# Choosing two nearest prototypes with the eight-largest instruction and one combined key

### What is the reference?

```python
def _L1_ffn_ref(x, prototypes, B, A, bias, temp):      # 32 prototypes, rank 16, width 128
    x2 = jnp.sum(xf * xf, axis=1, keepdims=True)
    p2 = jnp.sum(prototypes * prototypes, axis=1)
    d2 = x2 + p2[None, :] - 2.0 * (xf @ prototypes.T)
    dists = jnp.sqrt(jnp.maximum(d2, 0.0))
    t = jnp.maximum(jnp.abs(temp), 0.1)
    w = jax.nn.softmax(-dists / t, axis=1)
    topw, topi = jax.lax.top_k(w, 2)                   # ties go to the lower index
    topw = topw / jnp.sum(topw, axis=1, keepdims=True)
    for tslot in range(2):
        idx = topi[:, tslot]
        h = jnp.einsum('nri,ni->nr', B[idx], xf)
        y = jnp.einsum('nor,nr->no', A[idx], h) + bias[idx]
        out = out + topw[:, tslot:tslot + 1] * y
...
x = x + 0.5 * ffn0(ln(x));  x = x + latent_attn(ln(x));  x = x + 0.5 * ffn0(ln(x))
x = x + 0.5 * proto(ln(x)); x = x + local_attn(ln(x));   x = x + 0.5 * proto(ln(x))
```

### What was edited?

VectorE reads the cross products in PSUM itself and writes min(-(d2)/2, 0), from the halved sum of squares. The eight-largest instruction, once for each of the four token tiles, gives the two largest. Equality with the first (times 64) plus not-less than the second, times the index rank, makes one integer key, and a second round of the same instruction on the key gives the two one-hot rows. GpSimd takes both roots in one instruction. The list of ticks has 56 entries instead of 64, and the later ticks come 8 earlier; the work behind the weights is the same.

```diff
@@ -411,19 +411,23 @@
 
 
 
-    TICKS = 64
+    TICKS = 56
     LAST = 2 * NB - 1
-    WEIGH_AT, DOWN_AT, TURN_AT, BACK_AT, UP_AT = (42, 46, 47, 59), (29, 46, 50, 57), (49, 53, 58, 61), (45, 57, 61, 63), (60, 62, 62, 62)
+    WEIGH_AT, DOWN_AT, TURN_AT, BACK_AT, UP_AT = (34, 38, 39, 51), (21, 38, 42, 49), (41, 45, 50, 53), (37, 49, 53, 55), (52, 54, 54, 54)
 
     def __init__(self, nc, sb, m):
         self.nc, self.m = nc, m
         self.norm = Norm(nc, sb, m, "proto")
         t = lambda name: sb("proto_" + name, [P, NT, NPROTO])
         self.x2 = sb("proto_x2", [P, NT])
-        self.d2, self.eq, self.rest, self.key = t("d2"), t("eq"), t("rest"), t("key")
+        self.near_by, self.eq, self.rest, self.key = t("nearness"), t("equal_first"), t("in_top_two"), t("key")
         self.first, self.second, self.w = t("first"), t("second"), t("w")
-        self.dist = sb("proto_dist", [P, 2, NT])
-        self.small = sb("proto_small", [P, 10, NT])
+        self.x2_half = sb("proto_x2_half", [P, NT])
+        self.top_near = sb("proto_top_near", [P, NT, 8])
+        self.top_key = sb("proto_top_key", [P, NT, 8])
+        self.d2 = sb("proto_d2", [P, NT, 2])
+        self.dist = sb("proto_dist", [P, NT, 2])
+        self.small = sb("proto_small", [P, 4, NT])
         self.wT = sb("proto_wT", [P, P])
         self.hw = sb("proto_hw", [P, 2, NPROTO, RANK])
         self.hwT = sb("proto_hwT", [P, NR // P, L])
@@ -435,8 +439,8 @@
         self.wt_ps, self.wt_sb = s("weightsT"), s("weightsT_copied")
         self.h, self.hw_done, self.ht, self.ht_sb = s("down", NT), s("down_weighted", NT), s("downT", NT), s("downT_copied", NT)
         self.o, self.done = s("up"), s("x_added")
-        self.near = s("distances_squared")
-        self.top = Chain(nc, "proto_nearest_steps", 14)
+        self.near, self.two, self.keys = s("nearness", NT), s("two_largest", NT), s("two_largest_keys", NT)
+        self.top = Chain(nc, "proto_nearest_steps", 9)
 
     def down_bank(self, use, k):
         return self.m.main[k] if use == self.LAST else self.m.side[0]
@@ -449,22 +453,9 @@
 
     def vector(self, dve):
         nc, m, norm = self.nc, self.m, self.norm
-        d2, eq, key, first, second, small, top = self.d2, self.eq, self.key, self.first, self.second, self.small, self.top
-
-        def smallest(value, onehot, at, done, i):
-
-            v, kmax = small[:, at, :], small[:, at + 1, :]
-            dve.wait_ge(top.sem, top.step()) if i else None
-            if i == 0:
-                nc.vector.tensor_reduce(v, value, AX.X, ALU.min).then_inc(top.sem, 1)
-            elif i == 1:
-                nc.vector.tensor_tensor(eq[:, :, :], value, bc(v, 2, NPROTO), ALU.is_equal).then_inc(top.sem, 1)
-            elif i == 2:
-                nc.vector.tensor_tensor(key[:, :, :], eq[:, :, :], bc(m.rank_back[:, :], 1, NT), ALU.mult).then_inc(top.sem, 1)
-            elif i == 3:
-                nc.vector.tensor_reduce(kmax, key[:, :, :], AX.X, ALU.max).then_inc(top.sem, 1)
-            else:
-                nc.vector.tensor_tensor(onehot, key[:, :, :], bc(kmax, 2, NPROTO), ALU.is_equal).then_inc(done.sem, 1)
+        near, eq, rest, key, first, second, small, top = (self.near_by, self.eq, self.rest, self.key, self.first, self.second,
+                                                          self.small, self.top)
+        top_near, top_key = self.top_near, self.top_key
 
         def weigh(use, k):
             dve.wait_ge(self.h.sem, self.h.at(use, k + 1))
@@ -500,43 +491,65 @@
                 if t == 10 and use == self.LAST:
 
                     add(use - 1, b - 1)
-            elif 20 <= t < 25:
-                if t == 20:
-                    dve.wait_ge(self.near.sem, self.near.at(use))
-                    top.begin(use)
-                smallest(d2[:, :, :], first[:, :, :], 0, top, t - 20)
-            elif t == 25:
+            elif t == 15:
+                dve.wait_ge(self.sq.sem, self.sq.at(use))
+                top.begin(use)
+                nc.vector.tensor_scalar(self.x2_half[:, :], self.x2[:, :], 0.5, None, ALU.mult).then_inc(top.sem, 1)
+            elif t == 18:
+                dve.wait_ge(self.cross.sem, self.cross.at(use))
                 dve.wait_ge(top.sem, top.step())
-                nc.vector.scalar_tensor_tensor(self.rest[:, :, :], first[:, :, :], BIG, d2[:, :, :], ALU.mult, ALU.add).then_inc(top.sem, 1)
-            elif 26 <= t < 31:
-                if t == 26:
-                    dve.wait_ge(top.sem, top.step())
-                smallest(self.rest[:, :, :], second[:, :, :], 2, self.pair_done, t - 26)
-            elif t == 34:
+                for k in range(NT):
+                    nc.vector.tensor_scalar(near[:, k, :], m.side[1][:, k * NPROTO:(k + 1) * NPROTO], self.x2_half[:, k:k + 1], 0.0,
+                                            ALU.subtract, ALU.min).then_inc(self.near.sem, 1)
+            elif t == 19:
+                for k in range(NT):
+                    dve.wait_ge(self.near.sem, self.near.at(use, k + 1))
+                    nc.vector.max(top_near[:, k, :], near[:, k, :]).then_inc(self.two.sem, 1)
+            elif t == 20:
+                dve.wait_ge(self.two.sem, self.two.at(use, NT))
+                nc.vector.tensor_scalar(self.d2[:, :, :], top_near[:, :, 0:2], -2.0, None, ALU.mult).then_inc(top.sem, 1)
+                nc.vector.tensor_tensor(eq[:, :, :], near[:, :, :], bc(top_near[:, :, 0], 2, NPROTO), ALU.is_equal)
+                nc.vector.tensor_tensor(rest[:, :, :], near[:, :, :], bc(top_near[:, :, 1], 2, NPROTO), ALU.is_ge).then_inc(top.sem, 1)
+                top.step()
+            elif t == 21:
+                dve.wait_ge(top.sem, top.step())
+                nc.vector.scalar_tensor_tensor(rest[:, :, :], eq[:, :, :], 2.0 * NPROTO, rest[:, :, :], ALU.mult, ALU.add).then_inc(top.sem, 1)
+            elif t == 22:
+                dve.wait_ge(top.sem, top.step())
+                nc.vector.tensor_tensor(key[:, :, :], rest[:, :, :], bc(m.rank_back[:, :], 1, NT), ALU.mult).then_inc(top.sem, 1)
+            elif t == 23:
+                dve.wait_ge(top.sem, top.step())
+                for k in range(NT):
+                    nc.vector.max(top_key[:, k, :], key[:, k, :]).then_inc(self.keys.sem, 1)
+            elif t == 24:
+                dve.wait_ge(self.keys.sem, self.keys.at(use, NT))
+                nc.vector.tensor_tensor(first[:, :, :], key[:, :, :], bc(top_key[:, :, 0], 2, NPROTO), ALU.is_equal)
+                nc.vector.tensor_tensor(second[:, :, :], key[:, :, :], bc(top_key[:, :, 1], 2, NPROTO), ALU.is_equal).then_inc(self.pair_done.sem, 1)
+            elif t == 26:
                 dve.wait_ge(self.dist_done.sem, self.dist_done.at(use))
-                nc.vector.tensor_tensor(small[:, 4, :], self.dist[:, 1, :], self.dist[:, 0, :], ALU.subtract).then_inc(self.gap.sem, 1)
-            elif t == 37:
+                nc.vector.tensor_tensor(small[:, 0, :], self.dist[:, :, 1], self.dist[:, :, 0], ALU.subtract).then_inc(self.gap.sem, 1)
...
+            elif t == 55 and use != self.LAST - 1:
                 add(use, b)
         return tick
 
@@ -556,17 +569,10 @@
                     last.then_inc(self.sq.sem, 1)
             elif t == 14:
                 self.norm.scalar(act, use, self.norm_bank(use), self.xnT[:, :])
-            elif t == 18:
-                act.wait_ge(self.sq.sem, self.sq.at(use))
-                act.wait_ge(self.cross.sem, self.cross.at(use))
-                for k in range(NT):
-                    last = nc.scalar.activation(self.d2[:, k, :], m.side[1][:, k * NPROTO:(k + 1) * NPROTO], ACT.Relu,
-                                                bias=self.x2[:, k:k + 1], scale=-2.0)
-                last.then_inc(self.near.sem, 1)
-            elif t == 35:
+            elif t == 27:
                 act.wait_ge(self.gap.sem, self.gap.at(use))
-                nc.scalar.activation(self.small[:, 5, :], self.small[:, 4, :], ACT.Exp, scale=m.neg_inv_t[:, 0:1]).then_inc(self.e_done.sem, 1)
-            elif t == 44:
+                nc.scalar.activation(self.small[:, 1, :], self.small[:, 0, :], ACT.Exp, scale=m.neg_inv_t[:, 0:1]).then_inc(self.e_done.sem, 1)
+            elif t == 36:
                 act.wait_ge(self.wt_ps.sem, self.wt_ps.at(use))
                 nc.scalar.copy(self.wT[:, :], m.side[1][:, 0:P]).then_inc(self.wt_sb.sem, 1)
             elif t in self.BACK_AT:
@@ -583,11 +589,8 @@
             if t == 5:
                 self.norm.pool_rstd(pool, use)
             elif t == 22:
-                pool.wait_ge(self.top.sem, self.top.at(use, 1))
-                nc.gpsimd.tensor_tensor(self.dist[:, 0, :], self.small[:, 0, :], m.half[:, 0, :], ALU.pow)
-            elif t == 29:
-                pool.wait_ge(self.top.sem, self.top.at(use, 7))
-                nc.gpsimd.tensor_tensor(self.dist[:, 1, :], self.small[:, 2, :], m.half[:, 1, :], ALU.pow).then_inc(self.dist_done.sem, 1)
```

(22 more changed lines are left out.)

### Where does the old version spend its time?

The page is one execution under the profiler, slowest core; times in us unless marked ns, Lnnn a source line. Parts: engine busy times, 40 slices in busy tenths (PEclk is TensorE's granted clock), DMA queues, the critical chain, the costliest instruction groups (busy, mean ns, idle before and its releaser), DMA issues. The chain is left out here.

```text
span 470.9 us, 11336 instructions; the slowest of 8 cores (463.3 to 470.9 us)
## 1 busy us (share of the span) xinstructions
PE 382.8 (81%) x3659; PEld 284.7 (60%) x3659; DVE 230.2 (49%) x650; ACT 245.6 (52%) x884; POOL 161.7 (34%) x228
## 2 busy tenths in 40 slices
PE   4997558978979997997768078949889999889976
PEld 3883345646847675654556067527567787657935
DVE  2114546673564458765772734555264335443241
ACT  1224437885856786885832034645266557644121
POOL 4204105676544465667550010343031112221010
PEclk8699567999996999999999669979999999878867
DMA  6640002212153344120000000000000000000000
GB/s 155 131 155 8 0 14 76 53 41 59 34 157 113 79 163 119 30 63 3 1 1 0 1 1 2 0 3 2 1 2 3 2 1 3 2 1 1 3 22 22
DMA packets 20520, 18.01 MB, mean 38 GB/s; under 512 B 7536, under 2 KB 15536, under 8 KB 20208
## 3 DMA queue, kind: packets, MB, share of 16 engines
q1 hardware_dynamic: 17584, 13.10, 10.8%
q10 hardware_dynamic: 2880, 4.19, 2.8%
HBM read 7.32 MB, written 2.62 MB: 21 GB/s over the span
## 5 line engine op out<-in xcount | busy, mean ns | idle before, releaser
L1422 POOL TENSOR_TENSOR latent_p<-latent_p,latent_rinv 128x512 f32<-128x512 f32 (+1 forms) x96 | 83.6, 900 | 76.3 <-DVE latent_rinv L1290 76.2
L1365 ACT ACTIVATE latent_p<-bank,latent_nmax 128x128 f32<-128x128 f32 (+3 forms) x128 | 67.3, 538 | 24.8 <-DVE latent_nmax L1285 23.5
L1285 DVE TENSOR_REDUCE latent_nmax<-bank 128x1 f32<-128x384 f32 (+3 forms) x88 | 55.3, 637 | 36.5 <-PE bank L1499 36.4
L1497 PE MATMUL bank<-latent_stack,q_stack 128*128 128x128 f32 (+3 forms) x128 | 50.9, 446 | 8.2 <-DVE lat L1269 5.8
L1509 PE MATMUL bank<-ident,latent_p 128*128 128x128 f32 x320 | 45.6, 282 | 12.0 <-POOL latent_p L1422 5.3
L1881 ACT ACTIVATE local_p<-bank,local_nmax 128x65 f32<-128x65 f32 x128 | 38.8, 326 | 21.5 <-DVE local_nmax L1782 19.8
L1739 POOL TENSOR_TENSOR local_p<-local_p,local_rinv 128x256 f32<-128x256 f32 x32 | 19.8, 617 | 85.4 <-DVE local_rinv L1787 85.4
L1509 PEld LDWEIGHTS bank<-ident,latent_p 128*128 128x128 f32 x320 | 36.0, 145 | 17.3 <-issue 17.2
L1373 ACT COPY latent_pT<-bank 128x512 f32<-128x512 f32 x56 | 32.0, 591 | 18.2 <-PE bank L1509 17.7
L1497 PEld LDWEIGHTS bank<-latent_stack,q_stack 128*128 128x128 f32 x128 | 26.3, 208 | 17.8 <-issue 17.6
L363 PE MATMUL bank<-expert_w,moe_xnT 128*128 128x512 f32 x64 | 34.4, 626 | 1.9 <-DVE x_res L228 1.3
(11 more groups left out here) (233 smaller groups left out, 764.5 us busy)
## 6 DMA issues: line engine op xcount, KB each, us to landing
q_stack<-q_high SPq DMA_DIRECT2D x56, 64.0 KB, 2.0
q_stack<-q_low SPq DMA_DIRECT2D x56, 64.0 KB, 2.0
Wqk<-in_L_attn_w_qkv SPq DMA_DIRECT2D x2, 512.0 KB
products_per_g<-fold_buf ACTq DMA_DIRECT2D x1, 1024.0 KB, 5.7
rows_per_h<-products_per_g ACTq DMA_DIRECT2D x1, 1024.0 KB, 5.7
products_per_h<-fold_buf ACTq DMA_DIRECT2D x1, 1024.0 KB, 3.9
x_res<-in_L_attn_x_bld SPq DMA_DIRECT2D x2, 256.0 KB, 3.8
expert_w<-in_L_ffn_expert_w SPq DMA_DIRECT2D x1, 512.0 KB, 10.1
```

What stands on the lines that cost most here:

```text
L1285: nc.vector.tensor_reduce(self.nmax[:, u % 2, j0:j1], self.scored(u, beat), AX.X, ALU.max, negate=True).then_inc(self.mx.sem, 1)
L1365: nc.scalar.activation(self.p[:, u % self.PBUFS, j, 0:n], self.scored(u, beat)[:, j - j0, :], ACT.Exp, bias=self.nmax[:, u % 2, j:j + 1], ...
L1422: last = nc.gpsimd.tensor_tensor(pu, pu, bc(self.rinv[:, u % 4, j:j + 2], 2, end - start), ALU.mult)
L1497: nc.tensor.matmul(bank[:, j - j0, :], self.qS[:, (b * NG + g) % 2, j, qb * P:(qb + 1) * P], self.latS[:, b, 0:(qb + 1) * P], start=True, ...
```

### How long did it take before?

| | before |
|---|---|
| median of 3 runs | 473.73 us (470.76 to 511.23) |
| the profiled execution | 472.42 us, span 470.9 us on the slowest core |
| spans of the 8 cores | 463.3 to 470.9 us |
| busy: PE, DVE, ACT, POOL | 81%, 49%, 52%, 34% of the span |
| granted TensorE clock, 440 to 471 us | 0.73 |
| the same, 350 to 400 us | 1.00 |

### Faster or slower?

Change in run time: +1.3%.

The changed kernel took 478.98 us (median of 4 runs, 476.32 to 479.03) against 473.56 us before; the ratio is 1.013, with a 95% interval of 1.010 to 1.017. It is slower by 5.4 us, within 2%, and outside the range that was forecast.

The account below looks back on a forecast made before the run. The prediction took TensorE and the attention to bound most of the span, with the selection on the path only in the last use. From 472.4 us it took 1.3 and some tenths: 470.8 us, range 467.5 to 474.0.

Parts of the forecast that it names:

- The selection of the last use: Last use, alone at the end: cross products to distance gap shrink from 5.1 to 3.8 us, 1.3 us off the end.
- Four eight-largest instructions: In the new selection's stretch: 0.6 us for four on the nearness, and 0.6 us for four on the key.
- The single root: Last use: takes 1.1 us, starts some 1.4 us into the stretch, ends well before the one-hot rows.
- TensorE's down products: Last use: end at 457.31 us, transposes now begin about 457.6, so a faster selection could win little more.
- 0 to 1 us in the other uses: Three other uses: relieved ScalarE and GpSimd, and use 2's slightly earlier down products and transposes, together gain 0 to 1 us.
- VectorE's wait for the cross products: Rival, three uses: holds up the attention's row maxima about 2 us each, making 478 us; no chance of its own given.

### Why was the prediction wrong?

The forecast was 470.8 us, a little faster; the changed kernel took 478.98 us against 473.56 us. The main cause is the renumbered list of ticks, the slots into which each engine's steps of the prototype layer are put. The shorter list put the late steps of use 2 (the layer's third use on a core, woven into the second half of the local attention) ahead of the last units of that attention. These are the second down product, the second weighting and the first copy back. With the new selection kept, and only these steps and those behind them in use 2 put back to their old places, the ratio to the kernel before was 0.992 (0.988 to 0.995) instead of 1.013 (1.010 to 1.017).

- **The selection of the last use would take 3.8 us instead of 5.1.** Right: 3.66 us against 5.08. Four eight-largest instructions took 0.47 us, not the 0.6 estimated from the nearest shapes. The single root was put at 1.1 us and took 1.75 us by the trace, for 128x8 instead of 128x4; it ended at 461.90, before the last one-hot row began at 462.08, so it held nothing up. With eight empty slots put back in every use, so that all later steps had their old places, the new selection made the kernel 0.8% faster (ratio 0.992, 0.989 to 0.995).
- **TensorE's down products would be the next limit in the last use.** Not seen. The row behind it (450.62 to 457.31 us, the slowest core before) ran mostly at a granted clock of 0.50, and they took 6.69 us; in the changed kernel they took 3.68 us at full clock and ended at 461.96, 2.1 us before the weights.
- **The shorter list would bring 0 to 1 us in the other uses, since the down products and transposes of use 2 move "slightly earlier".** This is the step that failed, in sign and in size. The shift was seen, but it was priced as work on idle engines, and not as a place in an order in which every instruction waits for the one before it. A copy that waits 4.62 us for TensorE stood ahead of the exponentials of the attention's last unit, and these came 6.6 us after their row maximum instead of 1.6. At full clock the end of the attention (from its last row maximum to the end of its last output product) grew from 14.9 to 17.6 us, all of it TensorE's idle time. On four of eight cores the granted clock also fell from 1.00 (2.4 GHz) to 0.50 (1.2 GHz) there, and they took 20.2 to 21.2 us. The metric is the slowest core, so it saw those. With the late steps put back that stretch took 15.0 to 15.2 us on all cores. That it is the copy, and not the weighting or the down product moved with it, is read from the trace; no run moves the copy alone.
- **The strongest way to slower was VectorE's wait for the cross products in its own order, 2 us in each of three uses, 478 us.** The time was close, the mechanism was not it, and the price does not follow from its terms: 470.8 us and three times 2 us are 476.8. The wait is also in the kernel with the new selection and all old places, and that one was faster than before. It isn't nothing: in one use TensorE idled 0.52 us for a copy that came late behind it, and the stretch from the first to the thirteenth row maximum took 69.7 to 70.0 us there, against 68.0 to 68.2 before. The old selection, which has no such wait, took 483.6 us in the short list against 469.7 (ratio 1.029).

How much each use's list costs, in ratios: eight empty slots put back into the list of use 2 alone bring 1.6% (about 7.5 us), into that of use 1 alone (the one beside the first half of the local attention) 0.3% (about 1.4 us), into those of all uses 2.1%. That is more than the 2.8 us of idle time. Between the profiles of the changed kernel and of the one with only the late steps of use 2 put back, the mean span of the cores shrinks by 8.1 us: 4.1 us in the end of the attention, 0.8 us behind it and 3.2 us ahead of it.

Three things limit this account:

- A second stretch got longer, and putting the late steps of use 2 back does not mend it. (A row maximum is VectorE's step ahead of the exponentials of an attention unit; there are 32 on a core.) From the first to the thirteenth row maximum of the local attention the kernel before took 68.0 to 68.2 us, the changed kernel 72.1 to 73.4 us, the one with the late steps put back 72.0 to 73.4 us, the one with the old places for use 1 alone 69.8 to 72.1 us. At most 0.8 us of it is idle time of TensorE; the rest goes with 7 to 10 us more at a granted clock of 0.50, and what sets that off wasn't tried.
- The kernel before ran the end of the attention at a granted clock of 0.81 on six of eight cores in its profile, without idle time of TensorE in that stretch, and took 17.6 us there; what began it wasn't tried. So the comparison of the two profiles alone understates the loss at equal clock. The same holds the other way: that the kernel with the late steps put back is 0.8% faster than before, in spite of its longer first half, owes something, by the profiles, to the clock at which the kernel before was slow. From the last row maximum to the end of the span it took 40.8 to 41.2 us, against 41.9 us on core 0 of the kernel before and 47.4 to 48.5 us on the six cores at 0.81.
- The late steps alone gave 0.992 where the whole of use 2 gave 0.998; their intervals touch, the chips were different, and nothing settles whether the early places of the rest are worth something by themselves.

### What carries over to other kernels?

Where side work is woven into a main stage by a list of slots, its length is part of the schedule: removing steps moves every later step, and those of the work that shares the list. Before pricing that as free, write down for each engine what comes to stand ahead of what, and look for an instruction with a long wait on another engine in front of the main stage's next step. If a change shortens the list, keep the old places with empty slots first, measure, and only then move things.

### What did the runs show of the hardware?

- The eight-largest instruction on 128x32 float32 is cheap: four in a row took 0.47 us, about 0.1 us from one to the next. The four subtractions of the same shape just ahead of them, which read PSUM, took 0.73 us.
- The root on GpSimd, by the trace, where its spans are rough: 1.12 us for 128x4, 1.75 us for 128x8. Two of the first, which had run at separate times, cost 2.24 us together.
- Idle time of TensorE and a fall of its clock went together in some of the runs, and the fall then cost about as much as the idle time itself. The end of the attention has 2.6 to 2.8 us of idle time on every core of three kernels: the changed one, the one with the old places for use 1 alone and the old selection in the short list. There the granted clock fell to 0.50 (1.2 GHz) for 6.8 us on four, five and one of eight cores. In the changed kernel the cores with the fall took 2.6 to 3.6 us longer in that stretch. In the three kernels without that idle time and with the new selection it stayed at 1.00 on all 24 cores. But the kernel before has no idle time there either, and ran it at 0.81 on six of eight cores. So these runs show no rule, and that the idle time causes the fall isn't shown.
- The granted clock takes a third value in these records, 0.81: for 27 us without a break on core 5 of the kernel before, where TensorE took 17.6 us for what it did in 14.9 us at 1.00.
